# Gelu experts of a two-layer mixture kernel: both shared experts ahead of the routed tiles, two spline preparations ahead of the list, gathers back last

## The diff under test

Five things move, and no arithmetic changes.

1. PE and ACT run all eight shared steps ahead of the routed tiles. The list stands behind step 4's `go_down`, the counting behind step 0's. PE starts the routed tiles when all eight additions are done.
2. On DVE the first instruction of spline preparation 1 stands while ACT takes the exponential, the rest of it before the first addition; preparations 2 and 3 stand between the additions behind the list. The mixing weights are made as soon as the choice is known.
3. SP stores expert 1 and loads expert 4 before it reads `lots`; ACT stores expert 2 before the routed tiles. The tables shrink to `STORE = {2: 3, 7: 4, 14: 5}` and `LOAD = {2: 5, 7: 6, 14: 7}`; SP stores 6 and 7 at the end.
4. Behind the routed tiles nothing is left but the gathers back and the routed additions.
5. `begun` moves into the space of `wr[0]`.

```diff
     def prepare(self, eng, e):
+        self.begin(eng, e)
+        self.finish(eng, e)
...
-        STORE = {5: 1, 10: 2, 15: 3, 20: 4, 25: 5, 33: 6}
-        LOAD = {10: 4, 15: 5, 20: 6, 25: 7}
+        STORE = {2: 3, 7: 4, 14: 5}
+        LOAD = {2: 5, 7: 6, 14: 7}
...
                 splines.store(eng, 0)
                 splines.load(eng, 3)
+                splines.store(eng, 1)
+                splines.load(eng, 4)
                 eng.wait_ge(lots_ok, 1)
...
-                splines.store(eng, EXPERTS - 1)
+                for e in range(EXPERTS - 2, EXPERTS):
+                    splines.store(eng, e)
...
-                for s in range(TURNS):
-                    go_up(s)
+                for s in range(STEPS + 1):
+                    if s < STEPS:
+                        go_up(s)
+                    if TURNS <= s < STEPS:
+                        turn_mix(s - TURNS)
                     if s >= 1:
                         go_down(s - 1)
-                    if s == 2:
+                    if s == 1:
                         count()
-                go_down(TURNS - 1)
-                list_slots()
+                    if s == LISTED:
+                        list_slots()
...
-                eng.wait_ge(added, TURNS)
+                eng.wait_ge(added, STEPS)
...
-                for s in range(TURNS):
+                for s in range(STEPS):
                     gelus(s)
+                    if s == TURNS:
+                        eng.wait_ge(kept, 32)
+                    if s >= TURNS:
+                        copy_mix(s - TURNS)
+                splines.store(eng, 2)
...
+                splines.begin(eng, 1)
                 eng.wait_ge(s_exp, 1)
...
+                eng.tensor_tensor(mix[:, :, SHARED:], chosen[:, :, :], probs[:, :, :], ALU.mult).then_inc(mixed, 1)
+                splines.finish(eng, 1)
                 add_shared(0)
...
+                add_shared(1)
                 for i in range(PAIRED):
...
+                add_shared(2)
+                add_shared(3)
+                splines.prepare(eng, 2)
+                add_shared(4)
+                add_shared(5)
+                splines.begin(eng, 3)
+                add_shared(6)
+                splines.finish(eng, 3)
+                add_shared(7)
```

More of the change, by code:

```diff
@@ L532, in prepare, with begin @@
     def prepare(self, eng, e):
+        self.begin(eng, e)
+        self.finish(eng, e)
+    def begin(self, eng, e):
         a = e % self.BUFFERS
@@ L537, in prepare, with finish @@
            .then_inc(self.scaled[a], 1)
+    def finish(self, eng, e):
+        a = e % self.BUFFERS
+        first, scal12, last, scal3 = self.views(e)
         eng.tensor_tensor(last, last, scal3.unsqueeze(2).to_broadcast([P, CH1, BASES, P]), ALU.mult)\
@@ L626, in gelu_experts @@
         start = sb("start", [P, EXPERTS])
-        begun = sb("begun", [P, SLOT_TILES, EXPERTS])
         owner = sb("owner", [P, SLOT_TILES])
@@ L641, in gelu_experts @@
         wr = [sb(f"wr{i}", [P, ROW0]) for i in range(W_BUFFERS)]
+        begun = wr[0][:, 0:SLOT_TILES * EXPERTS].rearrange("p (n e) -> p n e", e=EXPERTS)
         back = [wr[m // (ROW0 // P)][:, m % (ROW0 // P) * P:(m % (ROW0 // P) + 1) * P] for m in range(PAIRED)]
@@ L659, in gelu_experts @@
         STEPS = SHARED * TURNS
+        LISTED = TURNS + 1
         normed = sem("normed")
@@ L841, in slot_down @@
                         mm.then_inc(y_summed, 1)
-                eng.wait_ge(acted, TURNS * CH0)
                 for n in range(2):
                     turn_x(n)
-                eng.wait_ge(added, TURNS)
+                eng.wait_ge(added, STEPS)
                 for n in range(SLOT_TILES + 1):
@@ L850, in _ @@
                     slot_down(n - 1)
[L852 to L860, removed]
             @block.scalar
@@ L926, in _ @@
                         splines.load(eng, LOAD[n])
-                for s in range(TURNS, STEPS):
-                    gelus(s)
-                    copy_mix(s - TURNS)
             @block.gpsimd
@@ L993, in add_shared @@
                        .then_inc(added, 1)
+                eng.wait_ge(chosen_ok, 1)
+                eng.tensor_tensor(mix[:, :, SHARED:], chosen[:, :, :], probs[:, :, :], ALU.mult).then_inc(mixed, 1)
+                splines.finish(eng, 1)
                 add_shared(0)
@@ L1046, in _ @@
                 eng.scalar_tensor_tensor(tokens[:, :], found, -1.0, empty[:, :], ALU.add, ALU.add).then_inc(tokens_ok, 1)
-                for s in range(1, TURNS):
-                    add_shared(s)
                 eng.tensor_copy(rows[:, :, :], slot[:, :, :]).then_inc(tokens_ok, 1)
-                eng.tensor_tensor(mix[:, :, SHARED:], chosen[:, :, :], probs[:, :, :], ALU.mult).then_inc(mixed, 1)
-                for e in range(1, 4):
-                    splines.prepare(eng, e)
+                add_shared(2)
[7 more added lines that the diff above has]
+                add_shared(7)
                 shape = [P, PAIRS, 2, BLK]
@@ L1079, in _ @@
                 for g in range(TURNS):
-                    add_shared(TURNS + g)
-                    eng.wait_ge(added, TURNS + g + 1)
                     add_routed(g)
```

## The program it belongs to

```python
hs = gelu(einsum('td,nfd->ntf', t, sw1) + sb1)          # two shared experts, 512 wide
shared = einsum('ntf,ndf->td', hs, sw2) + sb2.sum(0)
probs = softmax(t @ gate_w.T + gate_b)
top_v, top_i = top_k(probs, 2)
...                                                     # eight routed experts, weighted by cw
t = t + shared + routed
```

## Baseline

| | us |
|---|---|
| median of three runs | 990.04 |
| the profiled execution | 986.47 |
| its span, first to last instruction | 984.7 |
| the mixture changed here, in the span | 74.7 to 361.3 |
| of that: first shared expert and list, to the first gathered tile | 74.7 to 132.1 |
| routed tiles, to the last copied result | 132.1 to 286.9 |
| gathers back and second shared expert | 286.9 to 361.3 |
| second attention | 361.3 to 435.4 |
| spline experts | 435.4 to 984.7 |

### One profiled run, no edit

One profiled execution on the slowest core, in us unless ns is written; L12 is line 12 of the kernel. 1 busy time (PEld: TensorE's weight loads), 2 busy tenths in 40 slices (PEclk: granted clock), 3 DMA queues, 4 the chain that ended last, 5 costly groups with the idle time before them and its releaser, 6 DMA issues.

```text
span 984.7 us, 21777 instructions
## 1 busy us (share of the span) xinstructions
PE 805.3 (82%) x7434; PEld 752.2 (76%) x7434; DVE 612.1 (62%) x1256; ACT 559.8 (57%) x1339; POOL 300.4 (31%) x320
## 2 busy tenths in 40 slices
PE   4988957663773548964699999999999999999992
PEld 3765856663752347844699999999999999999992
DVE  3888596254400344966457787777777777777752
ACT  4864233432450217923277887777777777777751
POOL 1660076242117204820122222232222232322211
PEclk9995978677887686955599999999999999999997
DMA  9504446999762000011715645424353633430000
GB/s 345 238 4 162 156 158 244 394 375 408 268 256 73 22 14 2 3 49 44 298 27 185 210 149 160 149 59 132 128 190 119 202 107 113 148 107 11 8 9 5
DMA packets 48417, 141.06 MB, mean 143 GB/s; under 512 B 5883, under 2 KB 28805, under 8 KB 43237
## 3 DMA queue, kind: packets, MB, share of 16 engines
q1 hardware_dynamic: 35252, 97.49, 27.2%
q10 hardware_dynamic: 3968, 33.03, 8.3%
q0 software_dynamic: 9136, 9.77, 5.4%
HBM read 106.65 MB, written 33.62 MB: 142 GB/s over the span
## 4 chain that ended last, share of the span: by engine, by line
PE 49%; DVE 3%; ACT 1%; DMA 1%; issue 1%; POOL 0%; DVEq 0%; POOLq 0%; ACTq 0%
PE kan_ps_h L1512 30%; PE kan_ps_y L1526 16%; PE kan_ps_slots L1193 1%; PE kan_ps_slots L1201 1%; DMA kan_slot_x<-normed_dram,slots 1%; PE kan_ps_lists L1179 1%; PE kan_ps_x L1500 0%; PE kan_ps_h L1175 0%; DMA out<-kan_y_sb,kan_slots_y 0%; ACT kan_xt L1559 0%; DVE kan_hf L1661 0%; DVE kan_hfar L1657 0%; DVE kan_hnear L1658 0%; ACT kan_hnear L1573 0%; DVE kan_hf L1665 0%
## 5 line engine op out<-in xcount | busy, mean ns | idle before, releaser
L1512 PE MATMUL kan_ps_h<-kan_xf,kan_w 128*128 128x128 f32 x2496 | 305.9, 276 | 0.0
L1512 PEld LDWEIGHTS kan_ps_h<-kan_xf,kan_w 128*128 128x128 f32 x2496 | 292.9, 193 | 0.0
L1526 PE MATMUL kan_ps_y<-kan_w,kan_hf 128*128 128x128 f32 x1248 | 154.0, 277 | 8.3 <-DVE kan_hf L1665 8.3
L1526 PEld LDWEIGHTS kan_ps_y<-kan_w,kan_hf 128*128 128x128 f32 x1248 | 147.2, 194 | 8.8 <-issue 8.8
L1742 POOL DMA_INDIRECT out<-kan_y_sb,kan_slots_y x39 | 63.5, 1628 | 239.4 <-ACT kan_y_sb L1610 239.4
L938 POOL DMA_INDIRECT f_slot_x<-normed_dram,f_tokens x39 | 62.4, 1600 | 129.8 <-DVE f_tokens L1046 57.6
L1657 DVE TENSOR_TENSOR kan_hfar<-kan_ht,kan_hfar 128x1024 f32<-128x1024 f32 x39 | 48.1, 1233 | 84.3 <-ACT kan_hnear L1573 84.3
L905 ACT ACTIVATE f_slot_h<-f_ps_up,f_wr 128x128 f32<-128x128 f32 x156 | 44.6, 371 | 67.1 <-PE f_ps_up L828 52.4
L828 PE MATMUL f_ps_up<-f_slot_xT,f_wr 128*128 128x128 f32 x312 | 52.8, 324 | 35.8 <-DMA f_wr<-in_experts 35.8
L828 PEld LDWEIGHTS f_ps_up<-f_slot_xT,f_wr 128*128 128x128 f32 x312 | 47.8, 234 | 39.0 <-DMA f_wr<-in_experts 39.0
L536 DVE TENSOR_TENSOR sw_raw<-sw_raw,sw_scal 128x4096 f32<-128x4096 f32 x8 | 35.5, 4434 | 62.7 <-DMA sw_scal<-in_scalers 62.7
(11 more groups left out here) (243 smaller groups left out, 1614.4 us busy)
## 6 DMA issues: line engine op xcount, KB each, us to landing
kan_w<-w_dram SPq DMA_DIRECT2D x16, 2048.0 KB
kan_w<-w_dram SPq DMA_DIRECT2D x16, 1024.0 KB, 5.2
w_dram<-sw_raw ACTq DMA_DIRECT2D x6, 2048.0 KB, 8.8
f_wr<-in_experts SPq DMA_DIRECT2D x20, 514.0 KB, 7.6
sw_raw<-in_experts SPq DMA_DIRECT2D x4, 2048.0 KB, 9.7
sw_raw<-in_experts ACTq DMA_DIRECT2D x4, 2048.0 KB, 15.5
w_dram<-sw_raw ACTq DMA_DIRECT2D x6, 1024.0 KB, 11.9
sw_raw<-in_experts SPq DMA_DIRECT2D x4, 1024.0 KB, 11.3
```

Source lines behind the costliest of these rows:

```text
L1512: mm = eng.matmul(ps_h[n % 2][:, m, :], w12[n % 2][:, at:at + P], rhs, start=(c == 0), stop=(c == BASES))
L1526: mm = eng.matmul(ps_y[n % 2][:, :], lhs, w3[n % 2][:, i * P:(i + 1) * P], start=(i == 0), stop=(i == CH1 * FEAT - 1))
```

## A guess before measuring

Three lengths decide: the routed tiles' start, the routed stretch (DMA engines busy 0.80), and the end, where the shared expert stands still beside gathers. 31.4 - 33.3 - 27.55 = -29.5 us, from 990.04 to 960.5; range 943 to 987.

## Measured

The edit saved 2.8% of the run time.

| | before | after |
|---|---|---|
| median, runs on the same chip | 989.79 (989.25 to 990.14) | **961.91** (961.36 to 963.01) |
| the profiled execution | 986.47 | 963.01 |
| its span | 984.7 | 961.2 |
| first `slot_up` | 133.60 | 168.18 |
| from there to the last copied result | 153.34 | 120.82 |

The ratio of the runs is 0.972, 95% interval 0.9703 to 0.9737: 27.9 us less. The two profiled executions differ by 23.5 only. Forecast were 960.5 us and a range of 943 to 987.

What follows compares the result with a forecast made beforehand.

Steps and rivals of the forecast that it cites:

- The sum: Whole kernel: 31.4 - 33.3 - 27.55 = -29.5 us, profiled execution 957.0, median 960.5.
- The start: Ahead of the routed tiles: first slot_up at 165.0 instead of 133.60, 31.4 us later.
- the list 4.46: Ahead of the routed tiles on PE: the list takes 4.46 us, priced from rows at full clock.
- PE at full clock: Sign ahead of the first routed slot_up, near 165: PE at full clock and no idle of over 2 us.
- The stretch: First slot_up to last copied result: 120.0 us (97 to 141), 33.3 less, with 13.0 MB of transfers taken out.
- double as an upper end: Fetches at tiles 26 to 29 and 33 to 37: 0.8 us extra each with DMA engines free, at most double.
- The end: Last copy to end of statistics: 46.8 us instead of 74.35, gaining 27.55, with gathers at a pitch of 1.25.
- (a): Rival: PE's late signals come along, first six gathers beside steps 5 and 6; 28.5 us at the start, 989; chance 0.05.
- (b): Rival: DVE's signals late during gathers, all four groups of additions behind the last gather; three times 3.6, 971; chance 0.06.
- (c): Rival at the end: additions lock out the gathers behind them, 24 times 0.35, 8.4 us, 969; chance 0.05.
- (d): Rival: three store and load pairs within 12 tiles crowd, routed stretch stays over 149.5 us, 994; chance 0.11.
- (e): Rival: the routed stretch falls under 97 us, time below 937; chance 0.03.

Runs made afterwards that it cites:

- the run at 946: Changed kernel with the second shared expert back behind the routed tiles, four stores and three loads in tiles 5 to 19, POOL pausing after every eight gathers back: 946.03, ratio 0.958.
- the increments: Kernel before the change, with one semaphore increment on POOL ahead of each gather back: 989.25, ratio 1.0008.
- the later start: Kernel before the change, with POOL starting its 32 gathers back only when the fifth shared step is done: 989.76, ratio 1.001.
- the shared expert behind: Changed kernel with the second shared expert back behind the routed tiles, store 2 and load 5 moved into the tiles, other early transfers kept: 970.99, ratio 0.981.
- the window of eight: Kernel with pauses and SP's last two stores after the gathers, its pauses replaced by waits keeping at most eight gathers issued and not landed: 960.86.

## Review

### Why the prediction was right, point by point

**The sum.** The mechanism came as forecast: a later start, paid back by a stretch with fewer transfers in it and by an end without the wait. Start +34.58 (forecast +31.4), stretch -32.52 (-33.3), end -26.92 (-27.55): -24.86 instead of -29.5, and the rest of the span took 1.4 more. On its own ground, the profiled execution, the forecast was 957.0 and 963.01 came. That the median was hit to 1.4 us is partly luck: the profiled execution lay 3.3 under its median before and 1.1 over it after, and I had carried the old difference over.

**The start, 3.2 short.** Order and durations held, but one assumption did not: the step "the list 4.46" and the `go_up` behind it were priced at full clock. The clock was granted at half (0.51) from 136.0 to 142.9, after PE had been busy for 42.53 of 44.30 us at full clock; list and `go_up` take 5.47 and 4.95 there, 2.5 us more than forecast. The sign "PE at full clock" ahead of the first `slot_up` did not come. The price of the list was also not one of PE alone: in the kernel before the list ran beside the last of DVE's work that it reads, and with that done and the clock at 1.00 it takes 3.59 us (134.21 to 137.80 in the run with the old transfers). So the half clock cost 3.4 us, and a list priced too high hid 0.9 of it. The rest is the count, some 0.6 later, as was all of this execution from 80 us on, ahead of anything that moved. PE waited 0.61 for the last addition, forecast 1.2.

**The stretch, 0.8 off, by errors that cancel.** Extra over 1.90 a tile, forecast and measured: tiles 0 to 8, 8 and 10.4; 8 to 16, 9 and 11.0; 16 to 22, 15 and 16.6; 22 to 30, 5.5 and 3.7; 30 to 38, 6.5 and 3.2. The holds of ACT were 3.39, 4.85 and 4.43 against 4.5 taken. The sections with traffic cost more than I gave them, those with free DMA less: "double as an upper end" was not needed. The cause stands: with the old transfers the stretch is 147.91.

**The end, 0.6 off.** 31 pitches took 38.96, so 1.257 each. The first additions started at 307.40, though their gathers had been issued by 301, since they landed late beside SP's stores (in the run that moves these stores behind the gathers the first eight land as soon as the others); the additions behind them still kept up with their gathers, so the end did not wait for that.

**The rivals.** (a) did not come: the gathers of x ahead of the tiles are six, and beside runs of eight PE waited nowhere in the run at 946, and 2.38 us at most in the others with pauses of 1.8 us or more. (b) fell: the additions followed their gathers. (c) Gathers beside additions took 1.04, 0.99, 1.02 and 1.00 instead of 0.94, 0.3 us in all, not 8.4. The Trainium skill, SBUF — State Buffer, section Who interferes with whom, has a DVE instruction with two SBUF inputs contend with a GpSimd one that reads SBUF; beside these additions the trace shows next to nothing of it, beside longer DVE instructions it does (last section). (d) did not come: no hold of ACT was over 4.85 us and the stretch is 120.82. A stretch that hardly gets shorter is what the run with the transfers left in place shows, 147.91 us and 988.22, some 6 us under the price of (d); so what decided was taking the 13 MB out. (e) did not come: 120.82 against its 97 us.

**What I did not see.** I took the wait of 28.49 us as given and credited the change with avoiding it. Two lines on POOL avoid all but 2.38 us of it, and then the later start need not be paid: the shared expert belongs behind the tiles (946 us against 962).

### What to carry to other kernels

A stretch whose DMA engines are full is shortened by taking bytes out of it, and a transfer that nobody needs soon goes behind the next loads that somebody does need, on its queue too. When an engine's signals are late beside a run of gathers, break the run before moving the work; a pause of 2 us in ten was enough here. And when a change has two parts, price each alone: here one was worth nothing by itself.

### What the runs showed of the hardware

**Signals of PE stuck while POOL gathered back without a break.** In five kernels whose 32 gathers back followed each other at a pitch of 1.25 us (the one before, the increments, the later start, the shared expert behind, the window of eight), the signal of a `go_down` of PE sent 9 to 11 us after the first gather reached DVE 15 to 34 us late. The matmuls had ended by the profile, which models their ends, and PE had gone on to the next step. Signals sent in the first 3 to 5 us of the gathers came in time, and none was sent in between. A pause of 1.8 us or more after eight gathers lets the signals through (what is left of PE's wait is 2.38 us at most), 1.17 us only partly, and it makes no difference whether POOL waits or does something else in it (948.06 and 948.91). The last gather of eight landed 1.76 to 1.88 us after its row's end in the undisturbed pauses; so it would fit that every gather must have landed, but no run shows that by itself, and what holds the signals, and why they came free in the middle of a run at times, stays open. Gathers with short gaps are not enough for it: in the kernel before 17 gathers of x followed each other with 0.30 to 0.31 us between them from 126.70 to 162.80, and tiles 0 to 8 beside them lost 4.6 us only. Their pitch was 2.2 us on average, since many were lengthened as in the next paragraph:

```profile
129.44 4.01 POOL L938 DMA_INDIRECT f_slot_x<-normed_dram,f_tokens  x1 [0.30 <-issue]
```

Whether these longer gathers act as pauses was not tried.

The Trainium skill, Perfetto Trace Analysis, section Per-instruction lifecycle, says that a POOL DMA's interval in the profile ends with its last descriptor and not with its data; the 1.8 us between a gather's row and its landing agree.

**Long DVE instructions held a gather, short ones hardly.** The gather of x beside the first instruction of preparation 2 took 4.28 us, in the changed kernel:

```profile
142.04 4.42 DVE L540 TENSOR_TENSOR sw_raw<-sw_raw,sw_scal 128x4096 f32<-128x4096 f32 x1
143.02 4.28 POOL L944 DMA_INDIRECT f_slot_x<-normed_dram,f_tokens  x1 [0.30 <-issue]
146.37 2.28 DVE L546 TENSOR_TENSOR sw_raw<-sw_raw,sw_scal 128x2048 f32<-128x2048 f32 x1
147.60 1.87 POOL L944 DMA_INDIRECT f_slot_x<-normed_dram,f_tokens  x1 [0.30 <-issue]
```

Each of these two gathers ended 0.8 us behind the DVE instruction that it had found at work, and a gather takes 0.94 alone: as if it did its work only behind that instruction. Both these instructions and the routed additions have two inputs in SBUF; the additions of 0.35 us each lengthened their gathers by 0.1 at most. So what a gather loses here goes with the length of the one instruction that it meets, not with the sum of them.
